# Attention sums of a head pair in six strips of PSUM, and one product for both heads' below-sums in every pair

## What was changed

The six strips of 33 columns of a node tile are now ordered by part (s) and then by use (k): strip k = 0 of each part is for above-sums and shared by both heads of a pair, k = 1 and k = 2 hold the below-sums of two heads. The product of both heads' below-sums is one matmul in every pair; where the tables wrap, its slice takes slots 0 and 3. `above_only` writes strips 0 and 1, or 0 and 2, of both parts. Both strips k = 0 are cleared between the heads, twice as many columns as before, after a wait for the addition that reads them.

```diff
--- before.py
+++ after.py
@@ -333,8 +333,21 @@
                 return 1
             return 2 if h % 2 == half else 0
 
-        def first_column(h, half):
-            return 0 if linked_heads(h, half) else 3 * DC
+        def place(h, half):
+
+            if half == 1 and h in (0, H - 1):
+                return 0
+            leads = h % 2 == half
+            swapped = (h if leads else h - 1) % NB == NB - 1
+            return int(leads == swapped)
+
+        def sums(h, half, nodes):
+
+            b = place(h, half)
+            both_parts = node_ps[:, nodes, 0:6 * DC]
+            if isinstance(nodes, slice):
+                return both_parts.rearrange("p t (s k c) -> p t s k c", s=2, k=3)[:, :, :, 0:2 + b:1 + b, :]
+            return both_parts.rearrange("p (s k c) -> p s k c", s=2, k=3)[:, :, 0:2 + b:1 + b, :]
 
         def times_a(eng, i):
 
@@ -536,8 +549,8 @@
                     else:
                         act.wait_ge(mask_used, (h + 1) * T)
                     s = slice(half * T // 2, (half + 1) * T // 2)
-                    first = first_column(h, half)
-                    act.activation(both[:, s, :], node_ps[:, s, first + VC:first + 2 * VC], ACT.Copy, scale=1.0 / LO).then_inc(lo_ready, 1)
+                    act.activation(both[:, s, :].rearrange("p t (k c) -> p t k c", k=2), sums(h, half, s)[:, :, 1, :, :], ACT.Copy,
+                                   scale=1.0 / LO).then_inc(lo_ready, 1)
 
             def head(h):
                 k = h % 2
@@ -765,11 +778,12 @@
 
             def combine_half(h, half):
                 s = slice(half * T // 2, (half + 1) * T // 2)
-                first = first_column(h, half)
+                b4 = both[:, s, :].rearrange("p t (k c) -> p t k c", k=2)
                 dve.wait_ge(lo_ready, h * 2 + half + 1)
-                ins = dve.tensor_tensor(both[:, s, :], node_ps[:, s, first:first + VC], both[:, s, :], ALU.add)
+                ins = dve.tensor_tensor(b4, sums(h, half, s)[:, :, 0, :, :], b4, ALU.add)
                 if linked_heads(h, half) == 2:
-                    ins = dve.memset(node_ps[:, s, 3 * DC:4 * DC], 0.0)
+                    steps.done(ins)
+                    ins = dve.memset(node_ps[:, s, 0:6 * DC].rearrange("p t (s k c) -> p t s k c", s=2, k=3)[:, :, :, 0, :], 0.0)
                 ins.then_inc(sums_free, 1)
 
             def combine(h):
@@ -1084,25 +1098,22 @@
 
             def linked(h, half, j, n, first):
                 cols = slice(n * P, (n + 1) * P)
-                k, left = h % NB, linked_heads(h, half)
-                if left == 2 and k + 1 < NB:
-                    ins = pe.matmul(node_ps[:, n, DC:7 * DC].rearrange("p (k b c) -> p k b c", k=2, b=3)[:, :, 0:3:2, :],
-                                    adjT[:, j, cols].bitcast(F8),
-                                    tables[:, k:k + 2, j, :].rearrange("p k (b s c) -> p k b s c", b=2, s=2)[:, :, :, 1, :],
-                                    start=first, stop=False, skip_group_check=True)
-                else:
-                    for g in range(left):
-                        ins = pe.matmul(node_ps[:, n, (1 + 3 * g) * DC:(4 + 3 * g) * DC].rearrange("p (b c) -> p b c", b=3)[:, 0:3:2, :],
-                                  adjT[:, j, cols].bitcast(F8),
-                                  tables[:, (h + g) % NB, j, :].rearrange("p (b s c) -> p b s c", b=2, s=2)[:, :, 1, :],
-                                  start=first and g == 0, stop=False, skip_group_check=True)
-                return ins
+                below = node_ps[:, n, 0:6 * DC].rearrange("p (s k c) -> p s k c", s=2, k=3)
+                k = h % NB
+                if linked_heads(h, half) == 2:
+                    pair = slice(k, k + 2) if k + 1 < NB else slice(0, NB, NB - 1)
+                    return pe.matmul(below[:, :, 1:3, :], adjT[:, j, cols].bitcast(F8),
+                                     tables[:, pair, j, :].rearrange("p k (s b c) -> p s k b c", s=2, b=2)[:, :, :, 1, :],
+                                     start=first, stop=False, skip_group_check=True)
+                return pe.matmul(below[:, :, 1, :], adjT[:, j, cols].bitcast(F8),
+                                 tables[:, k, j, :].rearrange("p (s b c) -> p s b c", s=2, b=2)[:, :, 1, :],
+                                 start=first, stop=False, skip_group_check=True)
 
             def above_only(h, half, j, n, first):
                 cols = slice(n * P, (n + 1) * P)
-                at0 = first_column(h, half)
-                return pe.matmul(node_ps[:, n, at0:at0 + 2 * VC], masks[(h * T + j) % NM][:, cols].bitcast(F8),
-                                 tables[:, h % NB, j, :], start=first, stop=(j == T - 1), skip_group_check=True)
+                return pe.matmul(sums(h, half, n), masks[(h * T + j) % NM][:, cols].bitcast(F8),
+                                 tables[:, h % NB, j, :].rearrange("p (s b c) -> p s b c", s=2, b=2),
+                                 start=first, stop=(j == T - 1), skip_group_check=True)
 
             GROUPS_OF_MASKS = ((0, 4), (4, 2), (6, 2), (8, 2), (10, 2), (12, 4))
             halves = [range(half * T // 2, (half + 1) * T // 2) for half in range(2)]
```

## The program it belongs to

```python
seq = (x @ W_seq).reshape(N, H, DH)                 # N = 2048, H = 16 heads, DH = 32
scores = score1[:, :, None] + score2[:, None, :]
scores = jax.nn.leaky_relu(scores, negative_slope=0.2)
scores = scores + (1.0 - adj)[None, :, :] * -65500.0
attn = jax.nn.softmax(scores, axis=-1)
hidden = jnp.einsum('hij,jhd->ihd', attn, seq).reshape(N, D_IN)
hidden = hidden @ W_out + b_out
x = x + jax.nn.elu(hidden)
# then: layer norm, router, 8 experts of 256 slots each, output added to x
```

## Baseline

| | before |
|---|---|
| time, median of 3 runs | 970.0 us |
| the profiled execution's own time | 970.82 us |
| its span | 969.1 us |
| granted TensorE clock, mean | 0.971 of full speed |
| TensorE busy | 896.1 us (92%) |
| VectorE busy | 718.0 us (74%) |
| ScalarE busy | 681.8 us (70%) |
| mask products, L1104, 132 columns | 4096 |
| adjacency products of a pair, L1089, 132 columns | 1536 |
| adjacency products of one head, L1095, 66 columns | 1024 |
| waits of ScalarE's `both` (L540) for L1104, 110 to 520 us | 21.2 us in 17 waits |

### Its profile

How to read it: one execution, slowest core, us unless ns; L and a number is a source line. 1 busy time by engine, 2 the same in 40 slices (tenths; PEclk the granted TensorE clock), 3 DMA queues, 4 the chain that set the end, 5 groups by cost and what they waited for, 6 DMA issues and landing times.

```text
span 969.1 us, 23808 instructions
## 1 busy us (share of the span) xinstructions
PE 896.1 (92%) x10232; PEld 846.1 (87%) x10232; DVE 718.0 (74%) x1015; ACT 681.8 (70%) x657; POOL 44.9 (5%) x59
## 2 busy tenths in 40 slices
PE   1899489999999999999989947999999999999996
PEld 1899489999999999999978847898989898989895
DVE  6997599999999999998888847837465555556450
ACT  3797599999999999999958764636454554637350
POOL 3000000000000000000000250000000000000000
PEclk9999799999999999999999967999999999999998
DMA  7588211111111111112074272575656565657500
GB/s 273 220 306 289 93 46 45 45 46 46 46 45 46 46 45 46 46 45 100 3 294 184 99 280 90 180 239 187 215 178 228 185 236 173 216 178 239 180 32 14
DMA packets 54188, 133.35 MB, mean 138 GB/s; under 512 B 3890, under 2 KB 3890, under 8 KB 49984
## 3 DMA queue, kind: packets, MB, share of 16 engines
q1 hardware_dynamic: 51536, 124.25, 36.8%
q0 software_dynamic: 2560, 7.75, 2.0%
HBM read 115.69 MB, written 16.97 MB: 137 GB/s over the span
## 4 chain that ended last, share of the span: by engine, by line
PE 71%; ACT 16%; DVE 6%; issue 3%; DMA 2%; POOL 1%; SPq 0%; POOLq 0%; ACTq 0%; DVEq 0%
PE ps L1040 46%; ACT relu L548 15%; PE ps L1104 14%; PE ps L1089 4%; PE ps L1095 3%; PE ps L1035 2%; PE ps L1055 1%; PE ps L1161 1%; DVE both L770 1%; DVE w_times_a L343 1%; DMA router_sb<-in_L_ffn_router_w_dram 1%; DVE w_score L682 1%; ACT both L540 1%; DMA a_row<-s1T_dram 0%; POOL slots_dram L480 0%
## 5 line engine op out<-in xcount | busy, mean ns | idle before, releaser
L1104 PE MATMUL ps<-tables,mask 128*128 128x132 f16 x4096 | 354.5, 223 | 6.9 <-DVE ps L772 4.3
L548 ACT ACTIVATE relu<-a_row,steep_b 128x2048 fp8e4<-128x2048 f32 x176 | 334.8, 1990 | 4.9 <-DMA a_row<-s1T_dram 4.9
L1104 PEld LDWEIGHTS ps<-tables,mask 128*128 128x128 fp8e4 x4096 | 314.9, 98 | 8.6 <-issue 5.5
L1089 PE MATMUL ps<-tables,adjT 128*128 128x132 f16 x1536 | 180.6, 223 | 0.1
L986 DVE TENSOR_TENSOR w_lo<-w_raw,w_hi 128x2048 fp32r<-128x2048 f32 x64 | 144.5, 2287 | 43.8 <-ACT w_hi L595 35.5
L625 ACT ACTIVATE h_raw<-ps 128x512 f32<-128x512 f32 x64 | 38.3, 598 | 165.5 <-PE ps L1040 165.5
L1040 PE MATMUL ps<-xT_hi,w_hi 128*128 128x256 f32 x512 | 146.2, 286 | 1.4 <-DVE xT_lo L992 1.4
L1040 PE MATMUL ps<-xT_hi,w_lo 128*128 128x256 f32 x512 | 146.5, 286 | 0.0
L1089 PEld LDWEIGHTS ps<-tables,adjT 128*128 128x128 fp8e4 x1536 | 145.7, 98 | 0.3 <-issue 0.3
L1040 PE MATMUL ps<-xT_lo,w_hi 128*128 128x256 f32 x512 | 145.5, 284 | 0.0
L822 DVE TENSOR_TENSOR mask<-relu,adjT 128x512 int32<-128x512 int32 x176 | 119.0, 682 | 5.4 <-ACT relu L548 5.3
(11 more groups left out here) (160 smaller groups left out, 1272.1 us busy)
## 6 DMA issues: line engine op xcount, KB each, us to landing
w_raw<-in_L_ffn_w_dram SPq DMA_DIRECT2D x64, 1024.0 KB, 5.3
adj_in<-in_adj_dram SPq DMA_DIRECT2D x16, 1024.0 KB, 5.1
a_row<-s1T_dram SPq DMA_DIRECT2D x16, 1024.0 KB, 4.8
slots_dram<-slot_init SPq DMA_DIRECT2D x1, 4128.0 KB, 18.5
slot_rows<-slots_dram SPq DMA_DIRECT2D x16, 258.0 KB, 2.8
x_in<-in_x_dram SPq DMA_DIRECT2D x16, 256.0 KB, 5.0
rows<-in_x_dram SPq DMA_DIRECT2D x4, 1024.0 KB, 8.9
out_dram<-rows SPq DMA_DIRECT2D x16, 256.0 KB, 2.1
```

The source lines that it names most:

```text
L548: act.activation(relus[n][:], a_row[k][:], ACT.Relu, scale=STEEP, bias=steep_b[:, h, j:j + 1], saturate=False).then_inc(relu_ready, 1)
L1089: ins = pe.matmul(node_ps[:, n, DC:7 * DC].rearrange("p (k b c) -> p k b c", k=2, b=3)[:, :, 0:3:2, :], adjT[:, j, cols].bitcast(F8), tabl ...
L1104: return pe.matmul(node_ps[:, n, at0:at0 + 2 * VC], masks[(h * T + j) % NM][:, cols].bitcast(F8), tables[:, h % NB, j, :], start=first, st ...
```

## On the chip

The edit cost 0.57% of the run time.

The changed kernel takes 975.7 us (median of 6 runs, 974.54 to 976.61), beside 970.79 us for the kernel before on the same chip. The ratio is 1.0057, 95% interval 1.0046 to 1.0069, so it is slower: by 4.9 us as the two medians stand, by 5.5 us as the ratio does. Timed again later it took 975.97 us beside 970.35 us, ratio 1.0056 (1.0042 to 1.007).

What follows compares the result with a forecast made beforehand. TensorE was taken to bound odd heads, ScalarE's relus, then copy, addition and clearing the even ones. 970.0 - 1.3 + 2.0 + 0.4 gave 971.1 us, range 969.4 to 973.4 us, within 0.2% at 0.66.

Steps and rivals of the forecast that it cites:

- Who sets the time in the heads: Heads: TensorE sets odd heads; even heads are set by ScalarE's relus, then its half 0 copy, the addition and the clearing.
- At the end of odd heads: Clearing of half 1: no cost, since TensorE needs half 1 only after half 0's first products.
- The single product, forecast -1.3 us: Heads 3, 7, 11: 256 adjacency products of 66 columns become 128 of 132, 0.42 us less per wrapped pair, 1.3 us saved.
- The clearing, forecast +2.0 us: Even-to-odd head changes: clearing grows from 264 to 528 columns, 0.28 us added at each of seven, about 2.0 us.
- the wait ahead of it hardly costs: Wait between addition and clearing: hardly any cost, as the two already run one after the other.
- The strips, forecast +0.4 us: Odd heads' 256 mask products: if writing strips costs, up to 0.64 us a head; 0.4 us counted for a part.
- its way to the slower side: Strip writes cost half the upper bound in each of eight odd heads: 2.6 us more, 973.3 us; slower 0.27.
- Behind the heads, forecast nothing: Stage after the heads: the prediction's sum has no term for it.

## Afterwards

### Why the prediction was wrong

The forecast was no change, 971.1 us with a range up to 973.4 us. Measured were 975.7 us, a ratio of 1.0057. The main cause is the exchange inside the heads. From head 2 to head 15 the forecast had 1.1 us more (1.3 us saved, 2.0 and 0.4 us lost); the trace has 4.0 us more, made of 2.89 us for the clearing, 2.3 us for the new strips, above all the mask products that write strips 0 and 2, and 1.20 us won by the single product. To this came, in the two traces, about 1.5 us behind the heads from a lower TensorE clock.

**Who sets the time in the heads: right.** The forecast said that odd heads are set by TensorE and even heads by ScalarE, whose copy, VectorE's addition and the clearing then stand before the next odd head. With the clearing alone put into the kernel before, exactly this stretch grew (from the addition to the first product 1.18 to 1.53 us), and nothing hid it. At the end of odd heads the longer clearing cost nothing that shows.

**The single product, forecast -1.3 us: right.** Alone in the kernel before it made heads 2 to 15 shorter by 1.20 us, by 0.41 us in the stretch of heads 2 and 3. Halving the count of 256 small products in a head is worth no more, since TensorE's time goes by columns: two of 66 take about 3 ns more than one of 132 (0.41 us / 128).

**The clearing, forecast +2.0 us: the term was too small.** It cost 2.89 us over seven changes, 0.41 us each where 0.28 us was put. The doubled width takes 0.22 us (0.50 us in place of 0.28 us). The forecast said that the wait ahead of it hardly costs; alone in the kernel before, it lengthened heads 2 to 15 by 0.60 us, 0.09 us at a change; ahead of the wide clearing it is 0.12 us, as the clearing then starts 0.88 us after the addition's start in place of 0.76 us. The rest, 0.07 us, is that at six of the seven changes VectorE takes up the addition later, 0.70 us after the start of ScalarE's copy in place of 0.63 us: it has begun a mask instruction of 0.68 us 0.11 us into the copy. The Trainium skill, "VectorE: DVE Perf Modes", section "The DRAIN you can't avoid", reports that in a row of eight copies a semaphore after each costs nothing extra. This trace differs by some 0.08 us for an addition and a clearing, and here the measurement decides.

**The strips, forecast +0.4 us: this is the step that failed most.** The forecast had read from the rows that products which both read and write pieces of 33 columns are 2.5 ns slower, left open whether it is the reading or the writing, and counted only a small part of it. The writing costs by itself. With the changed kernel's mask products sent to strips 0 and 1, and all else as it was, 32 of them took 2.03 us in place of 2.08 us, and heads 2 to 15 took 1.39 us less. Strips 0 and 2 cost about 0.05 us / 32 = 1.6 ns a product. Each of the seven odd heads has 128 such products in half 0, and the three in wrapped pairs have 128 more in half 1. That is why an unwrapped pair pays 0.21 us beyond the clearing (46.50 us against 46.29 us, by ScalarE's copies at the end of odd heads) and a wrapped pair pays just about what its single product saves: 46.72 us in the changed kernel, 46.69 us with the clearing alone.

With the clearing taken back to its old size, the changed kernel was still 1.12 us longer over heads 2 to 15 than the kernel before; adding the 1.20 us that the product saves gives the strips' 2.3 us. Of it, 1.39 us is shown by the run that moved the writes. The other 0.9 us stands in the traces where that run left things as they were. In half 1 of the wrapped heads a mask product and the adjacency product beside it take 119.6 ns from start to start in place of 117.7 ns, 0.7 us for three times 128 such pairs. In head 15, where the adjacency product has 66 columns, such a pair takes 90.3 ns in place of 88.9 ns, about 0.2 us for 128. That second part is no matter of strips 0 and 2: the mask products of that half write two pieces of 66, and the pair takes 90.2 ns also in the run that moved the writes. The cause within it is open.

The rows that the forecast had used speak mostly of reading: in the changed kernel 32 adjacency products that read pieces of 33 and write pieces of 66 still take 1.91 us, against 1.92 us before, and 32 mask products that write the same way but read in a row take 1.86 us. The writing of strips, which the forecast took from the same difference, turned out to cost something of like size by itself. That its way to the slower side had +2.6 us for it, near the 2.3 us, is partly luck: it had 256 such products in each of eight odd heads at half of 2.5 ns, where at 1.6 ns there are 128 in four of the seven heads measured and 256 in three. This term alone put right would give 973.0 us, still inside the range; the clearing's 0.9 us and the stage behind the heads take it out.

The Trainium skill, "PSUM — Partial Sum Buffer", section "Specifications (TRN2)", says that PSUM has 8-byte cachelines and that "any non-contiguous AP slows matmuls significantly". The trace agrees in the direction for strips 0 and 2, by 1.6 ns in a product of about 58 ns; for two pieces of 66 columns it shows next to none (32 mask products in 2.03 us either way, and in head 0 in 1.86 us against 1.84 us).

**Behind the heads, forecast nothing: missed, and the cause is open.** From ScalarE's last copy of head 15 to GpSimd's first `newton` the changed kernel takes 51.15 and 51.18 us in its two traces, and the kernel before and the five variants 49.58 to 49.66 us. In the traces of the changed kernel alone the granted clock falls to 0.50 (1.2 GHz) for some 3 us at the first projection products, with TensorE fully busy. Before the fall its idle times are those of the others. Among the traces, the fall came in the kernel whose heads end latest (492.9 and 493.0 us, the others at 491.4 us or earlier), and no run moved that end by itself. The whole executions speak against tying it to this kernel. Five of the changed kernel's eleven have a mean clock of 0.973 or 0.974, against 0.970 and 0.969 in the two traces, and took 974.54 to 975.97 us. And the same low means occur in variants whose one trace has no such fall: with the wait alone added to the kernel before, four of ten executions have 0.969 or 0.970 and took 972.51 to 973.36 us, the other six 970.46 to 971.27 us. Of 36 executions of the kernel before, timed beside the variants, none is below 0.971. Where the clock fell in an execution without a trace is not on record. So the 1.5 us is shown for two of the changed kernel's longer executions, and is not shown to be a cost of any line of it. The Trainium skill, "TensorE: Matmul & The Clock Gate", section "What's actually happening", ties the clock to how busy the engine has been recently; the traces here, alike in that before the fall, can't decide more.

The sum for the heads closes by the runs: 2.89 + 2.3 - 1.20 = 4.0 us. With the 1.5 us behind them it is 5.5 us; the two traced spans differ by 5.8 us (974.9 - 969.1), and the other 0.3 us lies before the end of head 1 and behind the first `newton`. The executions of the changed kernel with the higher mean clock, 974.84 us in the middle, lie 4.1 to 4.5 us above the medians of the kernel before, about what the heads alone cost.

### What to carry to other kernels

Before merging two products, ask whether they cost by count or by columns: here 384 fewer matmuls were worth 1.2 us. Price what the merged form asks of others, above all an instruction that stands between two engines' turns, where each 0.1 us is paid once a turn (here the clearing between an even and an odd head, 0.41 us seven times). And where a slow form of an operation differs from a fast one in two ways at once, reading and writing here, the forecast has to carry both cases with real weight, or the difference has to be looked for in rows that separate them.

### What the runs showed of the hardware

- Writing 132 float32 columns to PSUM as four strips of 33, the middle two side by side, cost TensorE about 1.6 ns a product (32 in 2.08 us in place of 2.03 us). As two pieces of 66 it cost next to nothing (2.03 us either way; in head 0, 1.86 us against 1.84 us).
- Reading pieces of 33 columns costs too: 32 products that read so took 1.91 us from start to start, and 32 that read 132 in a row 1.86 us, both writing two pieces of 66.
- One product of 132 columns in place of two of 66 saved about 3 ns (0.41 us for 128).
- Clearing 528 columns of PSUM on VectorE takes 0.50 us and 264 columns 0.28 us, so 264 more cost 0.22 us.
- A wait of VectorE for its own addition ahead of the clearing put the clearing's start 0.08 us later.
- TensorE's clock fell to 1.2 GHz for some 3 us behind the heads in both traces of the changed kernel, and in none of the six traces of kernels whose heads ended 1.5 to 5.7 us earlier. Products of 512 columns then took 0.63 us in place of 0.39 us. By the mean clocks of whole executions, it need not have come in every execution of the changed kernel.
